# Expert blocks of a table: gathers four blocks ahead in place of six, pairs five in place of seven, the addition ahead of the gather

## The chip, the cores and the metric

The kernel runs on one core of a Trainium2 chip. The metric is the device time of one execution in microseconds (us). Three runs of the kernel before took 1760.51, 1768.58 and 1772.11 us; their median, 1768.58 us, is the time before.

The core has five engines that run side by side and meet by semaphores: PE (TensorE, the products), DVE (VectorE), ACT (ScalarE), POOL (GpSimd) and SP (SyncE). Here SP issues plain transfers, and POOL issues indirect ones: it gathers rows by a list of row numbers, and adds rows to rows of memory by such a list.

## The reference

Three residual layers on x, which is 16 batches x 128 tokens x 512: a cross attention on a context of 2048 rows, a self attention of 16 heads, and a mixture of experts. The change lies in the last one. Each of the 2048 tokens goes to the 4 best of 32 experts, and an expert takes up to 1024 pairs of token and weight:

```python
weights, indices = jax.lax.top_k(scores, TOP_K)          # 4 of 32
for e in range(E):
    pos = jnp.nonzero(pair_expert == e, size=C, fill_value=P)[0]
    ...
    out = swiglu(xf[tok], W1[e], W2[e], W3[e]) * w[:, None]
    y = y.at[tok].add(out)
z = swiglu(xf, Ws1, Ws2, Ws3)
return (y + z).reshape(B, S, D)
```

swiglu(x) is silu(x W1) * (x W3), times W2, with 512 x 256 and 256 x 512 weights for each expert, all in fp32.

## The kernel before

Three phases follow one another: `cross_attention`, `self_attention_and_routing` (it also writes the shared part z and the residual to `out`, and the list of pairs to `pair_of_slot`), and `experts`, the only one that changes. A product in fp32 is three products of rounded halves: hi x hi, hi x lo, lo x hi (`product`, L81 to L83). ACT makes the high halves (L1861), DVE the low ones (L1990).

**Blocks.** A block is 128 pairs of one expert. Every expert has two kept blocks, whatever it got: 64 blocks (STATIC), numbered j = 2e and 2e+1. Pairs beyond 256 of an expert go into blocks of a table, numbered n = 0, 1, ... (j = 64 + n), that are worked out on the chip; each engine reads the number of them, `used`, and runs a loop over the table in pairs of blocks (`turns_of_table`). In this input 14 are used. A kept pair of blocks shares one load of weights of 1536 KB; in the table each block loads its own.

**What one block passes through.** Its list of pairs (row number and weight): for the kept blocks loaded once, for a table block a load of 1 KB by SP (`fetch_pair`, L1757). Its rows are gathered by POOL into xg (L1807), 128 rows of 2 KB. PE transposes them (`turn_x`, L2070), multiplies by W1 and W3 (`go_up`), transposes the result of swiglu's first part (`turn_h`, L2086), and multiplies by W2 (`go_down`). ACT writes y with the weight of the pair (`y_out`, L1895). POOL adds y to the rows of `out` (L1810); additions that may meet the same row are held apart by a wait for the ones before to land.

**The order by hand.** Each engine runs its own program in order. In step j, PE does `turn_x(j+3)`, `go_up(j+2)`, `turn_h(j+1)`, `go_down(j)`; ACT and DVE follow the same offsets, and ACT ends its step with `y_out(j)`. On POOL the constant AHEAD (6) says how many blocks the gathers are ahead of the additions, in both stages: in the kept loop, for expert e, gathers of 2e+AHEAD and 2e+AHEAD+1, then a wait for all earlier additions, then the additions of 2e and 2e+1; in the table's loop, for block n, the gather of n+AHEAD (it waits for its pair to have landed), then the addition of n (it waits for y of n and the landing of addition n-1).

SP's step n of the table loads the weights of block n+4 into a ring of four (L1763, once DVE has made the last low half of the block that held the place), then waits until addition n-1 has landed (L1780), then loads the pairs of block n+7 into a ring of eight (ROWS), where n-1 had its place.

Of the kernel before, what the change touches and what calls it, by code (L numbers as in the profile page):

```python
# [49 lines left out]
def grant(eng, *tallies):  # L50

    for t in tallies:
        if t.credit:
            eng.sem_inc(t.sem, t.credit)
# [736 lines left out]
STATIC = 2 * E  # L791
# [9 lines left out]
ROWS = 2 * RING  # L801
# [852 lines left out]
def experts(nc, normed, pair_of_slot, W_expert, expert_count, ident_in, before_in, out):  # L1654
# [3 lines left out]
    OVER = FAR_EACH // P  # L1658
    W13 = KD * 2 * HE
    W2 = KH * D  # L1660
    AHEAD = 6
    with ExitStack() as stack:
        m = Memory(nc, stack, "ex")
        w_raw = m.sb("w_raw", [P, RING, W13 + W2])
# [49 lines left out]
        pair_landed = [m.sem(f"pair_landed{u}") for u in range(ROWS)]  # L1714
        gathered = [m.sem(f"gathered{u}") for u in range(ROWS)]
        added = m.sem("added")
# [17 lines left out]
        def turns_of_table(eng, step):  # L1734

            used = eng.value_load(table[0:1, 2 * TABLE:2 * TABLE + 1], min_val=0, max_val=NBLOCKS)
            with eng.Fori(0, TURNS) as i:
                for pair in range(0, ROWS, 2):
                    with eng.If(i * ROWS + pair < used):
                        for u in (pair, pair + 1):  # L1740
                            step(i * ROWS + u, u, i)
            return used

        @block.sync
        def _(sp):
            sp.dma_start(near_pair[:].rearrange("p n two -> p (n two)"), pair_of_slot[0:FAR].rearrange("(p n) two -> p (n two)", p=P)).then_inc(near_landed, 16)
            sp.dma_start(ident[:], ident_in).then_inc(const_landed, 16)
            sp.dma_start(before[:], before_in).then_inc(const_landed, 16)
            for v in range(RING):
                sp.dma_start(w_raw[:, v, :], W_expert[v]).then_inc(weights_landed[v], 16)  # L1750

            def table_row(n):
                return sp.value_load(table[0:1, bass.ds(n, 1)], min_val=0, max_val=NONE)  # L1753

            def fetch_pair(n, u):
                rows = pair_of_slot[bass.ds(table_row(n), P), :]
                sp.dma_start(far_pair[:, u, :], rows).then_inc(pair_landed[u], 16)  # L1757

            def fetch_weights(n, s):
                expert = sp.value_load(table[0:1, bass.ds(n + TABLE, 1)], min_val=0, max_val=E - 1)  # L1760
                sp.wait_ge(w2_lo_done.sem, w2_lo_done.value(n, E - RING + 1))
                sp.nop(nofuse=True)
                sp.dma_start(w_raw[:, s, :], W_expert[bass.ds(expert, 1)].rearrange("one p n -> p (one n)")).then_inc(weights_landed[s], 16)  # L1763

            sp.wait_ge(table_steps, 16)
            for n in range(ROWS - 1):
                fetch_pair(n, n)
            with sp.Fori(0, E // RING - 1) as i:
                for s in range(RING):
                    sp.wait_ge(w2_lo_done.sem, w2_lo_done.value(i * RING + s, 1))  # L1770
                    sp.nop(nofuse=True)
                    sp.dma_start(w_raw[:, s, :], W_expert[bass.ds(i * RING + (RING + s), 1)].rearrange("one p n -> p (one n)")).then_inc(weights_landed[s], 16)
            for n in range(RING):
                fetch_weights(n, n)

            def step(n, u, i):
                fetch_weights(n + RING, u % RING)

                sp.wait_ge(added, n * 16 + 16 * STATIC)
                sp.nop(nofuse=True)  # L1780
                fetch_pair(n + ROWS - 1, (u + ROWS - 1) % ROWS)

            used = turns_of_table(sp, step)

            pairs = (used + 1) // 2
            sp.wait_ge(added, pairs * 32 + 16 * STATIC)
            sp.nop(nofuse=True)
            for s in range(RING):
                sp.wait_ge(weights_landed[s], (pairs * 2 + (2 * RING - 1 - s)) // RING * 16 + 16 * (E // RING))
                sp.nop(nofuse=True)  # L1790
            for u in range(ROWS):
                sp.wait_ge(gathered[u], (pairs * 2 + (AHEAD + ROWS - 1 - u)) // ROWS * 16 + 16 * (STATIC // ROWS))
                sp.nop(nofuse=True)
                sp.wait_ge(pair_landed[u], (pairs * 2 + (2 * ROWS - 2 - u)) // ROWS * 16)
                sp.nop(nofuse=True)

        @block.gpsimd
        def _(pool):
            nc.gpsimd.memset(ones[:], 1.0)
            nc.gpsimd.iota(thresholds[:], pattern=[[P, OVER]], base=KEPT, channel_multiplier=0, allow_small_or_imprecise_dtypes=True)  # L1800
            nc.gpsimd.iota(expert_id[:], pattern=[[0, 1]], base=0, channel_multiplier=1, allow_small_or_imprecise_dtypes=True)
            nc.gpsimd.iota(expert_row[:], pattern=[[0, 1]], base=FAR, channel_multiplier=FAR_EACH, allow_small_or_imprecise_dtypes=True)
            nc.gpsimd.iota(block_id[:], pattern=[[1, TABLE]], base=0, channel_multiplier=0, allow_small_or_imprecise_dtypes=True)
            nc.gpsimd.iota(block_row[:], pattern=[[P, TABLE]], base=0, channel_multiplier=0, allow_small_or_imprecise_dtypes=True).then_inc(setup, 1)

            def gather(u, pairs):
                pool.indirect_dma_start(xg[:, u, :], None, normed, bass.IndirectOffsetOnAxis(ap=pairs, axis=0)).then_inc(gathered[u], 16)  # L1807

            def add_to_tokens(u, pairs):
                pool.indirect_dma_start(out, bass.IndirectOffsetOnAxis(ap=pairs, axis=0), y[:, u, :], None, compute_op=ALU.add).then_inc(added, 16)  # L1810

            def gather_kept(j, u):
                pool.wait_ge(turned.sem, turned.value(j, 1 - ROWS))
                pool.nop(nofuse=True)
                gather(u, near_pair[:, j, 0:1])

            def gather_far(n, u, landed):
                pool.wait_ge(turned.sem, turned.value(n, STATIC + 1 - ROWS))
                pool.wait_ge(pair_landed[u], landed)
                pool.nop(nofuse=True)  # L1820
                gather(u, far_pair[:, u, 0:1])

            def add_kept(j):
                pool.wait_ge(y_done.sem, y_done.value(j, 1))
                pool.nop(nofuse=True)
                add_to_tokens(j % ROWS, near_pair[:, j, 0:1])

            def add_far(n, u):
                pool.wait_ge(y_done.sem, y_done.value(n, STATIC + 1))
                pool.wait_ge(added, n * 16 + 16 * STATIC)  # L1830
                pool.nop(nofuse=True)
                add_to_tokens(u, far_pair[:, u, 0:1])

            grant(pool, turned)
            pool.wait_ge(near_landed, 16)
            for j in range(AHEAD):
                gather_kept(j, j)
            for e in range(E):
                for j in (2 * e + AHEAD, 2 * e + AHEAD + 1):
                    if j < STATIC:  # L1840
                        gather_kept(j, j % ROWS)
                    else:
                        gather_far(j - STATIC, j % ROWS, 16)

                if e:
                    pool.wait_ge(added, 32 * e)
                add_kept(2 * e)
                add_kept(2 * e + 1)

            def step(n, u, i):  # L1850
                a = (u + AHEAD) % ROWS
                gather_far(n + AHEAD, a, i * 16 + 16 * ((u + AHEAD) // ROWS + 1))
                add_far(n, u)

            pool.wait_ge(table_steps, 16)
            turns_of_table(pool, step)

        @block.scalar
# [283 lines left out]
def build(nc, x, ctx_rows, ctx_cols, w_cq, w_c, w_q, b_cq, b_c, b_q, W_lT, b_l, W_qkT, W_vT, W_g, W_s13, W_s2, W_expert,  # L2142
          ident, before, out):
    x1 = nc.dram_tensor("x1_rows", (B, P, D), F32).ap()
    normed = nc.dram_tensor("normed_rows", (ROWS_OUT, D), F32).ap()
    pair_of_slot = nc.dram_tensor("pair_of_slot", (SLOTS, 2), I32).ap()
    cross_attention(nc, x, ctx_rows, ctx_cols, w_cq, w_c, w_q, b_cq, b_c, b_q, W_lT, b_l, ident, x1)
    with ExitStack() as stack:
        expert_count = stack.enter_context(nc.sbuf_tensor("expert_count", [P, E], F32))
        self_attention_and_routing(nc, x1, W_qkT, W_vT, W_g, W_s13, W_s2, ident, before, normed, out, pair_of_slot, expert_count)  # L2150
        experts(nc, normed, pair_of_slot, W_expert, expert_count, ident, before, out)
# [49 lines left out]
```

## Time and profile before

| | us |
|---|---|
| median of three runs | 1768.58 |
| the profiled execution | 1773.39 |
| its span, first to last instruction | 1771.6 |
| PE busy | 1554.1 (88%) |
| DVE busy | 1092.5 (62%) |
| ACT busy | 919.2 (52%) |
| POOL busy | 485.2 (27%) |
| mean granted clock of PE | 0.918 |

Times within the trace count from the first instruction. The expert phase starts at about 1283 us. A row of a timeline has the start, the duration, the engine, the line, what is written from what is read, and in brackets how long the engine had been idle and what ended that. For the indirect transfers, POOL's duration is the issue alone; the time to landing is told by the view of transfers. The granted clock is the share of 2.4 GHz that PE was given.

### The profile page before, as it was taken

What the parts mean: (1) busy time and instruction counts of PE and PEld (TensorE: products, weight loads), DVE (VectorE), ACT (ScalarE), POOL (GpSimd) and SP (SyncE); (2) the same over time, 40 slices, a digit from 0 to 9 for tenths busy, and PEclk for the clock granted to TensorE, in tenths of its full rate; (3) what the DMA queues carried; (4) which work ended last, traced back from release to release, by engine and by line L of the source; (5) the groups of instructions that cost most, each with busy time, mean ns of one, the idle gap of its engine ahead of it and who ended that gap; (6) DMA issues with size and microseconds to landing.
All of it is one profiled execution on the core that took longest, in us unless ns stands there. A gap on an engine that the chain in (4) does not pass through costs nothing. (4 is left out here: it accounts for less than half of the span.)

```text
span 1771.6 us, 25670 instructions
## 1 busy us (share of the span) xinstructions
PE 1554.1 (88%) x7228; PEld 1246.1 (70%) x7228; DVE 1092.5 (62%) x1667; ACT 919.2 (52%) x1590; POOL 485.2 (27%) x424
## 2 busy tenths in 40 slices
PE   3899999999999993979988987997769999999764
PEld 3677777877777772766776776776657877777553
DVE  5788788788888853455344344433356777777654
ACT  5676777676767742341251152242036666666553
POOL 0111221111112202000400400310326666666442
PEclk8899999999999995978978988987879999999877
DMA  7766666766666634210111111010078999999866
GB/s 242 246 232 227 216 217 227 240 235 228 231 222 211 226 124 159 83 60 7 42 36 36 48 36 36 32 40 25 26 270 243 254 270 260 273 251 274 248 206 193
DMA packets 101759, 298.14 MB, mean 168 GB/s; under 512 B 16881, under 2 KB 34290, under 8 KB 94546
## 3 DMA queue, kind: packets, MB, share of 16 engines
q1 hardware_dynamic: 81714, 255.06, 42.2%
q0 software_dynamic: 20000, 42.55, 11.3%
q8 instruction: 19, 0.31, 0.1%
q14 instruction: 26, 0.21, 0.0%
HBM read 254.77 MB, written 34.41 MB: 163 GB/s over the span
## 5 line engine op out<-in xcount | busy, mean ns | idle before, releaser
L506 DVE TENSOR_TENSOR xa_ctx_lo<-xa_raw,xa_ctx_hi 128x1024 fp32r<-128x1024 f32 x256 | 338.2, 1347 | 59.5 <-ACT xa_ctx_hi L358 58.7
L358 ACT ACTIVATE xa_ctx_hi<-xa_raw 128x1024 fp32r<-128x1024 f32 x256 | 265.6, 1059 | 136.4 <-DMA xa_raw<-ctx_cols 62.1
L1990 DVE TENSOR_TENSOR ex_w_lo<-ex_w_raw,ex_w_hi 128x1024 fp32r<-128x1024 f32 (+1 forms) x96 | 169.6, 1769 | 85.6 <-ACT ex_w_hi L1861 83.8
L81 PE MATMUL ex_up<-ex_w_hi,ex_xT_hi 128*128 128x512 f32 x320 | 141.8, 443 | 37.1 <-DVE ex_w_lo L1990 34.6
L1861 ACT ACTIVATE ex_w_hi<-ex_w_raw 128x1024 fp32r<-128x1024 f32 (+1 forms) x96 | 143.3, 1496 | 45.6 <-DMA ex_w_raw<-W_expert 45.6
L1810 POOL DMA_INDIRECT out<-ex_y,ex_near_pair x64 | 135.0, 2109 | 113.0 <-ACT ex_y L1895 50.8
L82 PE MATMUL ex_up<-ex_w_lo,ex_xT_hi 128*128 128x512 f32 x320 | 133.8, 418 | 0.0
L83 PE MATMUL ex_up<-ex_w_hi,ex_xT_lo 128*128 128x512 f32 x320 | 133.5, 417 | 0.0
L308 POOL TENSOR_TENSOR xa_var_eps<-xa_mean_var,xa_eps_pow 128x1 f32<-128x1 f32 x16 | 3.0, 190 | 469.4 <-DVE xa_mean_var L525 469.4
L1046 POOL TENSOR_TENSOR sa_var_eps<-sa_mean_var,sa_eps_pow 128x1 f32<-128x1 f32 x32 | 6.1, 190 | 418.5 <-DVE sa_mean_var L1236 418.5
L81 PE MATMUL xa_scores<-xa_ctx_hi,xa_cw_hi 128*128 128x512 f32 x256 | 102.8, 402 | 7.2 <-DVE xa_cw_lo L506 7.2
L81 PE MATMUL xa_summed<-xa_ctx_hi,xa_probsT_hi 128*128 128x512 f32 x256 | 107.2, 419 | 0.3
L81 PEld LDWEIGHTS ex_up<-ex_w_hi,ex_xT_hi 128*128 128x128 f32 x320 | 65.0, 203 | 52.4 <-issue 40.2
L82 PE MATMUL xa_summed<-xa_ctx_lo,xa_probsT_hi 128*128 128x512 f32 x256 | 101.1, 395 | 0.0
L83 PE MATMUL xa_summed<-xa_ctx_hi,xa_probsT_lo 128*128 128x512 f32 x256 | 101.1, 395 | 0.0
L82 PE MATMUL xa_scores<-xa_ctx_lo,xa_cw_hi 128*128 128x512 f32 x256 | 100.9, 394 | 0.0
L83 PE MATMUL xa_scores<-xa_ctx_hi,xa_cw_lo 128*128 128x512 f32 x256 | 100.5, 393 | 0.0
L1127 ACT ACTIVATE sa_probs<-sa_scores,sa_neg_max 128x128 f32<-128x128 f32 x256 | 73.4, 381 | 37.9 <-DVE sa_neg_max L1259 37.9
L1990 DVE TENSOR_TENSOR ex_xT_lo<-ex_turn,ex_xT_hi 128x512 fp32r<-128x512 f32 x81 | 55.6, 686 | 58.5 <-ACT ex_xT_hi L1861 58.5
L1259 DVE TENSOR_REDUCE sa_neg_max<-sa_scores 128x4 f32<-128x512 f32 x64 | 43.7, 688 | 66.3 <-PE sa_scores L83 65.4
L1533 PEld LDWEIGHTS sa_work<-sa_v,sa_probsT 128*128 128x128 f32 x512 | 77.2, 231 | 10.5 <-ACT sa_probsT L1088 8.6
L1807 POOL DMA_INDIRECT ex_xg<-normed_rows,ex_near_pair x64 | 75.9, 1186 | 22.1 <-issue 18.9
(300 smaller groups left out, 3918.6 us busy)
## 6 DMA issues: line engine op xcount, KB each, us to landing
ex_w_raw<-W_expert SPq DMA_DIRECT2D x50, 1536.0 KB, 9.1
xa_raw<-ctx_cols SPq DMA_DIRECT2D x128, 512.0 KB, 4.5
xa_raw<-ctx_rows SPq DMA_DIRECT2D x128, 512.0 KB, 4.4
out<-sa_acc SPq DMA_DIRECT2D x18, 256.0 KB, 2.0
xa_x_in<-x SPq DMA_DIRECT2D x16, 256.0 KB, 5.4
xa_raw<-W_lT SPq DMA_DIRECT2D x8, 512.0 KB, 4.6
x_rows<-xa_x SPq DMA_DIRECT2D x16, 256.0 KB, 5.2
normed_rows<-sa_xn_second SPq DMA_DIRECT2D x16, 256.0 KB, 2.0
```

Source lines behind the costliest of these rows:

```text
L81: nc.tensor.matmul(out, sh, mh, start=first, stop=False)
L82: nc.tensor.matmul(out, sh, ml, start=False, stop=False)
L83: return nc.tensor.matmul(out, sl, mh, start=False, stop=last)
L358: return nc.scalar.activation(out, src, ACT.Copy)
L506: return V.tensor_tensor(out, raw, hi.bitcast(F32), ALU.subtract)
L1127: last = nc.scalar.activation(probs[:, h, :], S[:, c, r * P:(r + 1) * P], ACT.Exp, bias=neg_max[:, h:h + 1])
L1259: V.tensor_reduce(neg_max[:, 4 * c:4 * c + 4], S[:, c, :].rearrange("p (r n) -> p r n", n=P), AX.X, ALU.max, negate=True).then_inc(max_don ...
L1533: last = nc.tensor.matmul(work[h // 8][:, (h % 8) * VW:(h % 8 + 1) * VW], probsT[:, h, :], v[:, j, h, :], start=True, stop=True)
L1807: pool.indirect_dma_start(xg[:, u, :], None, normed, bass.IndirectOffsetOnAxis(ap=pairs, axis=0)).then_inc(gathered[u], 16)
L1810: pool.indirect_dma_start(out, bass.IndirectOffsetOnAxis(ap=pairs, axis=0), y[:, u, :], None, compute_op=ALU.add).then_inc(added, 16)
L1861: return nc.scalar.activation(out, src, ACT.Copy)
L1990: return V.tensor_tensor(out, raw, hi.bitcast(F32), ALU.subtract)
```

## The change

In `experts` alone: AHEAD becomes 4 and a new constant LEAD is 5; SP's first loads of pairs are five and not seven; SP's wait in step n of the table is for addition n-3 (n-2 where u is 1) and not n-1, and the pairs that it then loads are of block n+5; the final waits count accordingly; and in POOL's table step the addition of n comes before the gather, which is of block n+4. The text of the kept loop is unchanged, but it uses AHEAD too.

```diff
-    AHEAD = 6
+
+    AHEAD, LEAD = 4, 5
...
             sp.wait_ge(table_steps, 16)
-            for n in range(ROWS - 1):
+            for n in range(LEAD):
                 fetch_pair(n, n)
...
             def step(n, u, i):
                 fetch_weights(n + RING, u % RING)
 
-                sp.wait_ge(added, n * 16 + 16 * STATIC)
+
+                sp.wait_ge(added, n * 16 + 16 * (STATIC + LEAD + 1 - ROWS + (u == 1)))
                 sp.nop(nofuse=True)
-                fetch_pair(n + ROWS - 1, (u + ROWS - 1) % ROWS)
+                fetch_pair(n + LEAD, (u + LEAD) % ROWS)
...
-                sp.wait_ge(pair_landed[u], (pairs * 2 + (2 * ROWS - 2 - u)) // ROWS * 16)
+                sp.wait_ge(pair_landed[u], (pairs * 2 + (LEAD + ROWS - 1 - u)) // ROWS * 16)
...
             def step(n, u, i):
                 a = (u + AHEAD) % ROWS
+                add_far(n, u)
                 gather_far(n + AHEAD, a, i * 16 + 16 * ((u + AHEAD) // ROWS + 1))
-                add_far(n, u)
```

## Rows read from the trace of the kernel before

**Rows 1.** Busy time by stretch (kept, table): PE, PEld, DVE, ACT, POOL; clock, DMA share, GB/s.
```profile
1324.80:1638.10 313.30, 306.20 (x1493) 245.89 (x1492) 221.85 (x312) 201.97 (x312) 208.45 (x125) 0.99 0.94 261
1638.10:1760.50 122.40, 82.74 (x324) 64.14 (x322) 71.88 (x84) 62.09 (x83) 48.64 (x29) 0.84 0.76 234
```
**Rows 2.** The chain of waits, a link of the kept stage: start, us, what.
```profile
1508.20 6.75 DMA out<-ex_y,ex_near_pair
```
**Rows 3.** Waits from 1630 us on, and SP's own: us, times, longest.
```profile
ACT ex_w_hi L1861 <- DMA ex_w_raw<-W_expert: 45.6, 12, 8.3
...
POOL out L1810 <- DMA out<-ex_y,ex_far_pair: 35.7, 10, 5.5
...
SPq L1780 <- DMA out<-ex_y,ex_far_pair: 79.4, 13, 10.0
```
**Rows 4.** POOL's timeline, kept stage: additions (L1810) and a gather (L1807).
```profile
1324.80 1.56 POOL L1810 DMA_INDIRECT out<-ex_y,ex_near_pair  x1 [3.23 <-ACT ex_y L1895]
1326.66 2.82 POOL L1807 DMA_INDIRECT ex_xg<-normed_rows,ex_near_pair  x1 [0.30 <-issue]
...
1367.63 1.59 POOL L1810 DMA_INDIRECT out<-ex_y,ex_near_pair  x1 [2.19 <-ACT ex_y L1895]
...
1626.90 1.58 POOL L1810 DMA_INDIRECT out<-ex_y,ex_near_pair  x1 [0.31 <-issue]
```
**Rows 5.** Gathers issued at 1326.66, 1369.52, 1628.79, 1639.96 and 1622.20: us to landing.
```profile
ex_xg<-normed_rows,ex_near_pair POOLq DMA_INDIRECT x1, 5.8
ex_xg<-normed_rows,ex_near_pair POOLq DMA_INDIRECT x1, 5.2
ex_xg<-normed_rows,ex_far_pair POOLq DMA_INDIRECT x1, 7.4
ex_xg<-normed_rows,ex_far_pair POOLq DMA_INDIRECT x1, 5.1
ex_xg<-normed_rows,ex_far_pair POOLq DMA_INDIRECT x1, 3.8
```
**Rows 6.** POOL's timeline: last kept addition, first and last of the table's 14.
```profile
1638.06 1.59 POOL L1810 DMA_INDIRECT out<-ex_y,ex_near_pair  x1 [0.30 <-issue]
1639.96 1.01 POOL L1807 DMA_INDIRECT ex_xg<-normed_rows,ex_far_pair  x1 [0.30 <-issue]
1645.23 3.61 POOL L1810 DMA_INDIRECT out<-ex_y,ex_far_pair  x1 [4.26 <-DMA out<-ex_y,ex_near_pair]
...
1760.42 1.56 POOL L1810 DMA_INDIRECT out<-ex_y,ex_far_pair  x1 [2.96 <-DMA out<-ex_y,ex_far_pair]
```
**Rows 7.** Timelines of PE and ACT: transposes that open a step, y that ends it.
```profile
1359.33 0.72 PE L2070 MATMUL ex_turn<-ex_ident,ex_xg 128*128 128x128 f32 x4 [2.07 <-DMA ex_xg<-normed_rows,ex_near_pair]
...
1366.13 0.69 ACT L1895 ACTIVATE ex_y<-ex_down,ex_near_pair 128x512 f32<-128x512 f32 x1 [1.01 <-PE ex_down L83]
...
1509.17 0.66 PE L2070 MATMUL ex_turn<-ex_ident,ex_xg 128*128 128x128 f32 x4 [0.33 <-DMA ex_xg<-normed_rows,ex_near_pair]
...
1514.39 0.69 ACT L1895 ACTIVATE ex_y<-ex_down,ex_near_pair 128x512 f32<-128x512 f32 x1 [0.97 <-PE ex_down L83]
```
**Rows 8.** Busy time by stretch within the step of 1359.33; columns as in rows 1.
```profile
1359.30:1363.20 3.90, 3.87 (x12) 3.16 (x13) 1.91 (x2) 1.54 (x2) 0.61 (x1) 0.56 0.94 242
1363.20:1365.80 2.60, 2.60 (x13) 2.00 (x12) 0.89 (x3) 0.66 (x2) 1.62 (x1) 1.00 0.69 205
```
**Rows 9.** PE's timeline, two neighbours within the step of 1359.33.
```profile
1360.27 0.63 PE L82 MATMUL ex_up<-ex_w_lo,ex_xT_hi 128*128 128x512 f32 x1
1360.70 0.63 PE L83 MATMUL ex_up<-ex_w_hi,ex_xT_lo 128*128 128x512 f32 x1
```
**Rows 10.** Additions issued at 1638.06, 1677.57 and 1708.92: us to landing.
```profile
out<-ex_y,ex_near_pair POOLq DMA_INDIRECT x1, 6.4
out<-ex_y,ex_far_pair POOLq DMA_INDIRECT x1, 9.6
out<-ex_y,ex_far_pair POOLq DMA_INDIRECT x1, 4.5
```

## The prediction

> **What bounds the kernel now.** I read the busy time by stretch, the chain of waits, the waits of the last stretch, and then the timelines of POOL, PE and ACT around single blocks. The change touches the expert phase alone, the last quarter of the span.
>
> The expert phase has two stages. The kept stage (64 blocks, two per expert) is the stretch from 1324.80, where the addition of block 1 is issued, to 1638.10, just behind the issue of that of block 63: 313.3 us for 62 blocks, which is 31 pairs of 10.1 us. The reader sees PE busy for 306.2 of them, at a granted clock of 0.99 [rows 1]. The chain nevertheless runs over additions, one link of this kind to a pair of blocks: that of 1508.20 takes 6.75 us to land [rows 2]. Both limits lie close together; a block takes PE 4.9 us (306.2 over 62).
>
> The table stage has 14 blocks; from the addition of block 63 to the last of theirs are 122.4 us, 8.7 a block, and PE is busy for 82.7 of them [rows 1]. The waits there name three that hang together [rows 3]: an addition waits for the landing of the one before (35.7 us), SP waits for the same landing before it goes on to the next weights (79.4 us), so ACT waits for weights (45.6 us) and PE behind it.
>
> **What the code asks for.** In step j, PE starts with the transposes of block j+3 and ends with the down product of block j; ACT then writes y of block j, and POOL adds it. All of it is in order. So addition j can't be issued before gather j+3 has landed.
> - Before, table stage: gather n+6 is issued in POOL's step n, ahead of addition n. Gather j+3 thus stands ahead of addition j-3: two whole steps of slack.
> - After, table stage: gather n+4 is issued behind addition n. Addition n+1 needs y of n+1, that needs PE's step n+1, and that begins with the transposes of n+4. So addition n, gather n+4, step n+1 and addition n+1 form a ring of one block, with nothing beside it.
> - AHEAD is also the constant of the kept loop, whose order isn't changed. There gather 2e+4 now stands behind addition 2e-1 and is needed first in step 2e+1, whose y is added as 2e+1: a ring of one pair. Before, it was gather 2e+6, needed in step 2e+3, so the same ring had two pairs of time (20.2 us).
>
> **The ring's terms.**
> - Addition to landing of the gather behind it. Four second additions of a kept pair were issued 0.8 us behind their y, as all will be in the ring; the rows have three, at 1324.80, 1367.63 and 1626.90 (the fourth lies between them). A gather is issued 1.9 us later, as at 1326.66 [rows 4], and lands 5.8, 5.2 and 7.4 us after that [rows 5]: 7.7, 7.1 and 9.3 us. The gather of 1326.66 took 2.82 us to issue. With one of 1.01 us, behind the addition at 1638.06 [rows 6], it is 1.9 + 5.1 [rows 5] = 7.0 us. Bounds 7.0 and 9.3; I take 7.7, the row of the stage's start, where the transfers are least crowded, as they will be at a slower pace.
> - Landing to the end of y. At full clock the transposes start at 1509.17 and y ends at 1514.39 + 0.69 = 1515.08: 5.9 us [rows 7]. After a wait of 2.07 us they start at 1359.33 and y ends at 1366.13 + 0.69 = 1366.82: 7.5 us [rows 7]; the granted clock was 0.56 up to 1363.20 and 1.00 behind it [rows 8], the lower level (1.2 GHz) and then the higher (2.4 GHz). In the ring PE waits longer than that: of a 16 us pair it works 6.5 + 4.9 (two steps) and waits 4.6. So 7.5 us; bounds 5.9 and 7.5.
> - End of y to addition: y ends at 1366.82, the addition starts at 1367.63: 0.8 us [rows 4, 7].
>
> Sum: 7.7 + 7.5 + 0.8 = **16.0 us** for a pair in the kept stage and for a single block in the table stage.
>
> **The change part by part.**
> - Kept stage: 31 x (16.0 - 10.1) = +183 us. Bounds: 13.7 us (7.0 + 5.9 + 0.8) gives +112, 17.6 us (9.3 + 7.5 + 0.8) gives +233.
> - Table stage: the first addition there still follows the landing of block 63's, 7.2 us as now (1638.06 to 1645.23 [rows 6]); its y needs only gather 67, issued with 66. Then 13 x 16.0 = 208 us. 215 in place of the 122.4 up to 1760.42 [rows 6]: +93 us. Lower bound 13.7 us a block: +63. Upper: every block loads weights, and an addition behind a weight load took 9.6 us to land [rows 10]; with a gather landing 0.6 us behind its addition (1639.96 + 5.1 against 1638.06 + 6.4 [rows 5, 6, 10]) that is 10.2 + 7.5 + 0.8 = 18.5 us: +125. I take the middle: SP will issue weights some 4 us ahead of the addition, so they are mostly through.
> - Tail: the last gather lands 7.7 us after the last addition and not 4.5 as the addition does (1.9 + 5.8 against the 4.5 of an addition without weights ahead [rows 10]): +3 us.
> - SP's wait on the addition moves back two blocks (one where u is 1). It takes SP's 79.4 us of waits [rows 3] off the weights, and with it ACT's 45.6 us. Worth up to 45.6 us by itself; here nothing, since PE stands at the transposes before it gets to the weights. Its cover is the ring; without the ring it would be a gain (a rival below).
> - Pairs five ahead: gather n+4 takes a pair that SP fetched in step n-1, once addition n-4 (or n-3) had landed. At 16 us a block that is long done. The waits of gathers for their pairs go; nothing of that was on the path of the ring. Two loads fewer at the phase's start: nothing, the far gathers come 300 us later.
> - POOL's two instructions of a step change places. The addition no longer waits behind a gather whose pair is late; the landing of the addition before, for which it waits now (35.7 us [rows 3]), comes some 7 us before it is asked for.
>
> 183 + 93 + 3 = +279 us. The profiled execution took 1773.4 us, 1.8 over its span and 4.8 over the median of the runs (1768.6), so 2052 for such an execution and **2047 us** for the median.
>
> A rule that would change the first term: the Trainium skill, DMA: Bandwidth & Descriptors, Anatomy of one DMA, puts a transfer issued from GpSimd at about 2.0 us plus its bytes at 436 GB/s. For a gather of 256 KB that is an estimate of 2.6 us, where the rows have 5.1 to 7.4; by it the ring would take 1.9 + 2.6 + 7.5 + 0.8 = 12.8 us and the sum would be 31 x 2.7 + (7.2 + 13 x 12.8 - 122.4) = +135 us. Behind an addition the trace doesn't agree with it.
>
> **Rivals.**
> - *Light transfers.* At the slower pace the queues are emptier, and the gather lands in 3.8 us, the quickest of its stretch [rows 5]. 1.9 + 3.8 + 5.9 + 0.8 = 12.4 us: kept 31 x 2.3 = +71, table 7.2 + 161 - 122.4 = +46: 1886 us. For it: DMA's share falls from 0.94. Against: that gather came second, with no addition right ahead of it. The rule just named, of the Trainium skill's page DMA: Bandwidth & Descriptors, points this way.
> - *PE stays slow.* With 4.6 to 9 us of waiting in 16, the clock stays at the lower level for the whole step: 18 products 0.43 us apart, as at 1360.27 and 1360.70 [rows 9], and 0.9 us of transposes make 8.6 us, y at 9.7 us. 18.2 us: +251 and +121: 2144 us. Against: in [rows 8] it rose after 3.9 us.
> - *Table stage only.* The kept stage would hide its gathers: +93 + 3, 1864 us. It needs a ring under 10.1 us, where the lowest bounds give 13.7.
> - *Not slower.* The freed SP decides: weights come early, ACT's 45.6 us of waits vanish, the table stage falls to 14 additions of 4.5 us [rows 10] and some 0.8 between: 122 falls to about 74 us, 1720 us. It decides only if the gather is no part of the ring, that is if it lands within 8.7 - 5.9 - 0.8 = 2.0 us of its addition's start. No row has less than 5.7.
>
> **How the numbers follow.** Forecast 0.74, light transfers 0.09, PE slow 0.09, table stage only 0.05, not slower 0.03. The forecast's bounds are 1768.6 + 112 + 63 + 2 = 1946 and 1768.6 + 233 + 125 + 3 = 2130. With PE slow taken in, the range is 1940 to 2150, and 0.17 lies outside. Over 1% (about 18 us, what a measurement here can tell from no change): faster 0.03, within 0.01, slower 0.96.
>
> **What would show it.** Right: in both stages the transposes wait for gathers, some 5 us a pair and 9 us a table block; POOL's additions follow their y by 0.8 us; ACT no longer waits for weights; PE's busy share of the kept stage falls from 98% to about 70%, the granted clock with it. Wrong: kept pairs still 10.1 us apart (the ring isn't closed as I read it), or gathers landing under 5 us (first term), or y 5.9 us after the transposes in spite of the waits (second term).

## The result and the profile after

The changed kernel takes 2023.36 us (median of four runs, 2019.91 to 2026.23) where the kernel before takes 1766.76 us (four runs): ratio 1.1475, interval 1.143 to 1.152. It is 257 us slower; forecast were 279.

Its page, first line, and the busy time of the two stages (columns as in rows 1; bounds are again the additions of block 1, block 63 and the last one):

```profile
span 2024.4 us, 25654 instructions
...
1318.50:1811.00 492.50, 371.51 (x1488) 292.41 (x1487) 223.91 (x311) 203.69 (x311) 215.50 (x125) 0.83 0.65 168
1811.00:2013.00 202.00, 95.80 (x330) 73.80 (x328) 74.12 (x84) 65.23 (x84) 35.05 (x28) 0.73 0.49 137
```

Against [rows 1]: the kept stage went from 313.3 to 492.5 us, the table stage from 122.4 to 202.0. That is +179.2 and +79.6. The expert phase began 6.3 us earlier in this execution (the first bound, 1318.5 against 1324.8, in phases that the change leaves alone) and the end lies 0.3 us further behind the last addition. 179.2 + 79.6 - 6.3 + 0.3 = 252.8 us, the difference of the spans. PE's busy share of the kept stage fell from 98% to 75%, its granted clock from 0.99 to 0.83, and DMA's share from 0.94 to 0.65: every engine has less to do at a time, so no engine became the bound.

The waits of the kept stage, then those of the table stage (us, times, longest; line numbers are two higher than before):

```profile
POOL out L1812 <- ACT ex_y L1897: 261.5, 31, 26.3
...
PE ex_turn L2072 <- DMA ex_xg<-normed_rows,ex_near_pair: 113.0, 29, 4.1
...
POOL out L1812 <- ACT ex_y L1897: 167.2, 14, 13.3
...
PE ex_turn L2072 <- DMA ex_xg<-normed_rows,ex_far_pair: 104.4, 13, 9.8
```

The additions of the table now wait for y, and none but the first for the landing of the one before. The row of ACT that waited for weights [rows 3] is gone. PE waits at the transposes, 13 times of 14, for 8 us each.

One turn of each ring, in the timelines of POOL, PE and ACT, the kept stage first:

```profile
1398.02 1.58 POOL L1812 DMA_INDIRECT out<-ex_y,ex_near_pair  x1 [8.21 <-ACT ex_y L1897]
1399.90 2.81 POOL L1809 DMA_INDIRECT ex_xg<-normed_rows,ex_near_pair  x1 [0.31 <-issue]
...
1405.12 1.11 PE L2072 MATMUL ex_turn<-ex_ident,ex_xg 128*128 128x128 f32 x4 [3.88 <-DMA ex_xg<-normed_rows,ex_near_pair]
...
1413.06 0.69 ACT L1897 ACTIVATE ex_y<-ex_down,ex_near_pair 128x512 f32<-128x512 f32 x1 [0.99 <-PE ex_down L83]
...
1414.55 1.59 POOL L1812 DMA_INDIRECT out<-ex_y,ex_near_pair  x1 [8.64 <-ACT ex_y L1897]
...
1907.17 1.56 POOL L1812 DMA_INDIRECT out<-ex_y,ex_far_pair  x1 [11.62 <-ACT ex_y L1897]
1909.03 1.01 POOL L1809 DMA_INDIRECT ex_xg<-normed_rows,ex_far_pair  x1 [0.30 <-issue]
...
1913.33 1.12 PE L2072 MATMUL ex_turn<-ex_ident,ex_xg 128*128 128x128 f32 x4 [7.83 <-DMA ex_xg<-normed_rows,ex_far_pair]
...
1919.93 0.69 ACT L1897 ACTIVATE ex_y<-ex_down,ex_far_pair 128x512 f32<-128x512 f32 x1 [1.01 <-PE ex_down L83]
...
1921.48 1.56 POOL L1812 DMA_INDIRECT out<-ex_y,ex_far_pair  x1 [11.44 <-ACT ex_y L1897]
```

Read downward, each row starts when the one above lets it: addition, gather, landing, transposes, y, next addition. In the kept stage 7.1 + 8.6 + 0.8 = 16.5 us for this pair (a mean of 492.4 / 31 = 15.9); in the table stage 6.2 + 7.3 + 0.8 = 14.3 us for this block (a mean of 15.0 over the last 12). The chain of waits of the changed kernel says the same in its own words (start, us, what):

```profile
1399.90 5.17 DMA ex_xg<-normed_rows,ex_near_pair
1405.07 0.04 issue
1405.12 1.11 PE ex_turn L2072 x4
...
1413.06 0.70 ACT ex_y L1897
...
1416.44 5.24 DMA ex_xg<-normed_rows,ex_near_pair
```

The links of [rows 2], which are landings of additions, have given way to landings of gathers.

### The profile page after: what moved, and what is told of

Same layout as the page of the kernel before. It is cut to its first block and busy times, and to the rows that moved or that the text cites. A ratio compares the mean times of both kernels' runs of the same rounds, so it can differ in the third digit from the quotient of the medians.

```text
span 2024.4 us, 25654 instructions
## 1 busy us (share of the span) xinstructions
PE 1625.9 (80%) x7228; PEld 1297.1 (64%) x7228; DVE 1096.7 (54%) x1667; ACT 924.6 (46%) x1590; POOL 477.8 (24%) x422
## 5 line engine op out<-in xcount | busy, mean ns | idle before, releaser
L2072 PE MATMUL ex_turn<-ex_ident,ex_xg 128*128 128x128 f32 x324 | 72.2, 364 | 231.7 <-DMA ex_xg<-normed_rows,ex_near_pair 119.3
L2072 PEld LDWEIGHTS ex_turn<-ex_ident,ex_xg 128*128 128x128 f32 x324 | 50.3, 184 | 256.8 <-DMA ex_xg<-normed_rows,ex_near_pair 133.0
L1863 ACT ACTIVATE ex_xT_hi<-ex_turn 128x512 fp32r<-128x512 f32 x81 | 48.2, 595 | 274.2 <-PE ex_turn L2072 274.1
L81 PE MATMUL ex_up<-ex_w_hi,ex_xT_hi 128*128 128x512 f32 x320 | 168.6, 527 | 2.4 <-issue 2.4
L1812 POOL DMA_INDIRECT out<-ex_y,ex_near_pair x64 | 102.3, 1599 | 287.6 <-ACT ex_y L1897 269.7
L82 PE MATMUL ex_up<-ex_w_lo,ex_xT_hi 128*128 128x512 f32 x320 | 156.4, 489 | 0.0
L83 PE MATMUL ex_up<-ex_w_hi,ex_xT_lo 128*128 128x512 f32 x320 | 152.6, 477 | 0.0
L1809 POOL DMA_INDIRECT ex_xg<-normed_rows,ex_near_pair x64 | 114.5, 1789 | 21.7 <-issue 11.9
L81 PEld LDWEIGHTS ex_up<-ex_w_hi,ex_xT_hi 128*128 128x128 f32 x320 | 81.7, 255 | 19.3 <-issue 2.7
```

Of the source, the lines that this page charges most:

```text
L81: nc.tensor.matmul(out, sh, mh, start=first, stop=False)
L82: nc.tensor.matmul(out, sh, ml, start=False, stop=False)
L83: return nc.tensor.matmul(out, sl, mh, start=False, stop=last)
L1863: return nc.scalar.activation(out, src, ACT.Copy)
L2072: last = nc.tensor.transpose(turn[u % 2][:, k * P:(k + 1) * P], xg[:, u, k * P:(k + 1) * P], ident[:])
```

## The experiments

The theory: the gather's place in POOL's order closes a ring (addition, gather, step of PE, addition), one pair long in the kept stage and one block long in the table. Rivals: the order of addition and gather costs by itself; the shorter lead of the pairs, or SP's moved wait, costs; the transfers or the lower clock are what is long. In all of them the kernel before ran beside, with medians of 1758 to 1761 us; a ratio is taken against that, with a 95% interval in brackets. A stage's time is from addition to addition, as above.

### One stage at a time

The table as changed, the kept loop as before:

```diff
-            for j in range(AHEAD):
+            for j in range(6):
                 gather_kept(j, j)
...
-                for j in (2 * e + AHEAD, 2 * e + AHEAD + 1):
+                for j in (2 * e + 6, 2 * e + 7):
+                    if j >= STATIC + AHEAD:
+                        continue
```

> The table's loop as in the changed kernel (gather four ahead, behind the addition, pairs five ahead), the kept loop's gathers six ahead as before. If the two rings add up, kept pairs stay 10.1 us apart, table blocks are 15.0 us apart as in the changed kernel (180 us for the last 12), and the time is 1767 + 80 = 1847 us (1835 to 1860). If the slowdown came from something common to both stages (SP's earlier loads, say), the kept pairs would be slower here too: above 1900.

Measured: 1853.95 us, ratio 1.0546 (1.0476 to 1.0616). POOL's timeline, additions of blocks 1, 63, 65 and 77:

```profile
1323.18 1.58 POOL L1812 DMA_INDIRECT out<-ex_y,ex_near_pair  x1 [3.22 <-ACT ex_y L1899]
...
1642.59 1.56 POOL L1812 DMA_INDIRECT out<-ex_y,ex_near_pair  x1 [0.30 <-issue]
...
1668.75 1.56 POOL L1812 DMA_INDIRECT out<-ex_y,ex_far_pair  x1 [12.83 <-ACT ex_y L1899]
...
1847.92 1.56 POOL L1812 DMA_INDIRECT out<-ex_y,ex_far_pair  x1 [11.33 <-ACT ex_y L1899]
```

Kept pairs are 319.4 / 31 = 10.3 us apart, table blocks 179.2 / 12 = 14.9 us.

The kept loop as changed, the table as before:

```diff
-            for j in range(AHEAD):
+            for j in range(4):
...
-                for j in (2 * e + AHEAD, 2 * e + AHEAD + 1):
+                for j in (2 * e + 4, 2 * e + 5):
...
+            for n in (4, 5):
+                gather_far(n, n, 16)
             pool.wait_ge(table_steps, 16)
```

> The kept loop's gathers four ahead, the table's loop as before (gather six ahead and ahead of the addition, pairs seven ahead; gathers of table blocks 4 and 5 follow the kept loop). If the two rings add up: kept pairs 15.9 us apart, table stage about 122 us, 1767 + 179 = 1946 us (1930 to 1965). If the order of addition and gather were the cause, the kept loop, whose order is unchanged, would keep its 10.1 us: 1767.

Measured: 1940.22 us, ratio 1.1037 (1.0968 to 1.1105). Additions of blocks 1, 63 and 77:

```profile
1318.04 1.59 POOL L1810 DMA_INDIRECT out<-ex_y,ex_near_pair  x1 [3.23 <-ACT ex_y L1897]
...
1806.59 1.58 POOL L1810 DMA_INDIRECT out<-ex_y,ex_near_pair  x1 [8.59 <-ACT ex_y L1897]
...
1920.89 1.57 POOL L1810 DMA_INDIRECT out<-ex_y,ex_far_pair  x1 [3.84 <-DMA out<-ex_y,ex_far_pair]
```

Kept pairs 488.6 / 31 = 15.8 us, table 114.3 us. The table's loop is that of the kernel before, whose profiled execution took 122.4 us for it: one execution gives this stage's time, and the +79.6 above, to some 8 us only. The two runs lie 93 and 180 us over the kernel before, 273 together where the whole change has 257: the parts add up roughly, and no run shows where the 16 us come from. Each stage has its own ring, and each ring appears where its edit stands and nowhere else. The larger part of the loss is in the stage whose text the change doesn't touch.

### The order alone

```diff
-                gather_far(n + AHEAD, a, i * 16 + 16 * ((u + AHEAD) // ROWS + 1))
                 add_far(n, u)
+                gather_far(n + AHEAD, a, i * 16 + 16 * ((u + AHEAD) // ROWS + 1))
```

> The kernel before with one edit: in the table's loop the addition is issued ahead of the gather (still six ahead, pairs seven ahead). By the ring, addition n, gather n+6 and step n+3 make three blocks of some 15 us in all, 5 us a block, under the 8.7 of now: no change, or a few us less since the addition no longer stands behind a gather whose pair is late: 1750 to 1775. If the order itself costs (the gather queued behind the addition), the table stage grows as in the changed kernel: about 1847.

Measured: 1757.46 us, ratio 0.9984 (0.9956 to 1.0012): no change. Its table stage took 112.2 us in the profiled execution. With six ahead, an addition ahead of the gather costs nothing. The opposite edit, the changed kernel with its gather put first again (lead still four), tells what the order does when the lead is short:

> The changed kernel, but with the gather ahead of the addition in the table's loop again (gathers four, pairs five ahead). The table's ring then has two blocks: addition n-1, gather n+4, step n+1, addition n+1. The run with gathers five ahead showed 18.0 us for such a ring of two, 9.0 a block: the 14 blocks take some 128 us in place of 202, so 2017 - 74 = 1943 us (1930 to 1965); the kept pairs stay at 15.9 us. If the order doesn't matter at a lead of four: 2017.

Measured: 1960.67 us, ratio 1.1137 (1.1057 to 1.1218). From block 63's addition to the last:

```profile
1809.86 1.59 POOL L1812 DMA_INDIRECT out<-ex_y,ex_near_pair  x1 [8.63 <-ACT ex_y L1897]
...
1946.90 1.56 POOL L1812 DMA_INDIRECT out<-ex_y,ex_far_pair  x1 [11.15 <-ACT ex_y L1897]
```

137.0 us in place of 202.0 (some 128 were expected). The order is worth one block of lead: 65 us here, nothing where the lead is long enough.

### One block more of lead

The changed kernel with `AHEAD, LEAD = 5, 6` (and SP's stricter wait where u is 0):

> The changed kernel with gathers five ahead and pairs six ahead (SP waits for addition n-2). By the ring the table has two blocks for 15 us (7.5 a block) and SP's weights come earlier than before, so 7.5 to 8.7 a block; kept: gather 2e+5 is needed one step later, and addition 2e-1 to 2e+3 takes 7.1 + 4.9 + 5.9 + 0.8 = 18.7 us for two pairs, under 20.2. So 1750 to 1770, the cost of the change gone with one block of lead. If latency grows in proportion to the lead (no threshold), about half of the +257 us is left: 1890.

Measured: 1776.68 us, ratio 1.0085 (1.005 to 1.0119). One block of lead takes off 94% of the loss, so the loss doesn't follow the lead in proportion; but the time is 0.85% over the kernel before and lies above the range that I gave. In the table the ring still binds: PE waits for seven gathers, 42.1 us in all. The ring of two blocks takes 18.0 us (additions of blocks 65, 67, ... 77 at 1663.79 to 1771.57: 107.8 / 6), not 15. That left open what makes the same ring longer. The transfers of the table stage, us to landing (median), of the changed kernel:

```profile
ex_w_raw<-W_expert SPq DMA_DIRECT2D x13, 1536.0 KB, 6.5
out<-ex_y,ex_far_pair POOLq DMA_INDIRECT x14, 4.8
...
ex_xg<-normed_rows,ex_far_pair POOLq DMA_INDIRECT x13, 4.2
```

and of the kernel with five ahead:

```profile
ex_w_raw<-W_expert SPq DMA_DIRECT2D x13, 1536.0 KB, 8.0
out<-ex_y,ex_far_pair POOLq DMA_INDIRECT x13, 5.0
...
ex_xg<-normed_rows,ex_far_pair POOLq DMA_INDIRECT x13, 5.4
...
ex_xg<-normed_rows,ex_far_pair POOLq DMA_INDIRECT x1, 9.1
```

(the last row is the one gather of 1692.99). Gathers land later where a weight load comes every 9 us. To see whether it is the weights, the next run has the table's weight loads carry 16 columns of 3072:

```diff
-                sp.dma_start(w_raw[:, s, :], W_expert[bass.ds(expert, 1)]...
+                sp.dma_start(w_raw[:, s, 0:16], W_expert[bass.ds(expert, 1), :, 0:16]...
```

> As the run with gathers five ahead behind the addition, but the table's weight loads carry 16 columns of 3072 (the table blocks then work on wrong weights; this run is for its time alone). It tests what crowds the first term. If weights in flight ahead of a gather make the difference between 18.0 us for the table's ring of two blocks and the 15.0 us of the changed kernel's ring of one, the ring falls to about 15 us, 7.5 a block: 14 x 1.4 = 20 us less than 1777, so 1757 (1745 to 1765), with gathers landing in 4 to 5 us. If the gather's landing is long for another reason (the additions themselves, DVE), it stays at 18.0 and 1777.

Measured: 1744.6 us, ratio 0.9892 (0.9853 to 0.9932). Additions of blocks 65 and 77:

```profile
1651.43 1.57 POOL L1812 DMA_INDIRECT out<-ex_y,ex_far_pair  x1 [4.37 <-ACT ex_y L1897]
...
1737.37 1.56 POOL L1812 DMA_INDIRECT out<-ex_y,ex_far_pair  x1 [4.17 <-ACT ex_y L1897]
```

85.9 / 6 = 14.3 us for two blocks. So the weights in flight are the difference, 3.7 us of the ring of 18.0. It lies in the gathers on the ring's path: in the chain of waits those of the run with five ahead land in 7.5 to 9.1 us (mean of five 8.2), those of the run with light weights in 4.2 to 5.6 (mean of six 4.5). The ring's length isn't a constant: weight loads that come every 9 us make its gathers land later than those that come every 15 us.

### The pairs and SP's wait

The changed kernel with pairs seven ahead and SP's wait for addition n-1, as before:

```diff
-    AHEAD, LEAD = 4, 5
+    AHEAD, LEAD = 4, 7
...
-                sp.wait_ge(added, n * 16 + 16 * (STATIC + LEAD + 1 - ROWS + (u == 1)))
+                sp.wait_ge(added, n * 16 + 16 * (STATIC + LEAD + 1 - ROWS))
```

> The changed kernel, but pairs loaded seven ahead and SP waiting for addition n-1 as before; gathers four ahead, behind the addition. By the ring neither SP's wait nor the pairs' lead is on the path: 2017 us (2005 to 2030), the changed kernel's time. If the shorter lead of the pairs were part of the slowdown, it would be faster than 2000; if SP's later weights came to bind, slower than 2035.

Measured: 2030.69 us (2027.37 and 2034.01), ratio 1.1535 (1.145 to 1.162), just above the range I gave. Its stages are those of the changed kernel: 489.7 us kept (1328.91 to 1818.62), 202.1 table (to 2020.75). The surplus stands ahead of the experts: block 1's addition came at 1328.91 and not at 1318.53. The pairs' lead and SP's wait are off the path.

### The clock

The changed kernel, with PE doing transposes of the identity while it waits for the gather:

```diff
             def turn_x(j, u, landed, warm=0):
-                pe.wait_ge(gathered[u], landed)
                 pe.wait_ge(xT_lo_done.sem, xT_lo_done.value(j, -1))
+                for k in range(warm):
+                    nc.tensor.transpose(turn[u % 2][:, 0:P], ident[:], ident[:])
+                pe.wait_ge(gathered[u], landed)
```

> The changed kernel, with PE doing transposes of the identity into the bank of the next transposes while it waits for the gather (24 in odd kept steps, 48 in each table step; they change no result). By the theory the second term, landing to the end of y, was long (7.3 to 8.6 us) because PE started at the lower clock; kept busy it should fall toward 5.9, so kept pairs to some 14 us and table blocks to some 13.2: 31 x 1.9 + 13 x 1.8 = 82 us less, 1935 us (1915 to 1960). If the clock isn't the cause (ACT or DVE hold y back), 2017 or more.

Measured: 1953.05 us, ratio 1.1094 (1.1014 to 1.1174). Busy time by stretch, kept and table:

```profile
1318.00:1746.50 428.50, 389.16 (x2240) 326.16 (x2239) 224.04 (x311) 203.32 (x310) 215.41 (x125) 1.00 0.75 192
1746.50:1939.00 192.50, 155.49 (x994) 136.94 (x992) 74.16 (x84) 65.04 (x84) 35.07 (x28) 0.92 0.50 144
```

At a granted clock of 1.00 a kept pair takes 428.4 / 31 = 13.8 us, 2.1 less than the changed kernel. One turn of it, in the chain of waits (start, us, what):

```profile
1400.87 0.39 POOL out L1812
...
1408.09 0.66 PE ex_turn L2074 x4
...
1413.30 0.70 ACT ex_y L1897
```

Addition to landing is 7.2 us as before; landing to the end of y is 5.9, the size at full clock in [rows 7]. So some 2 us of a kept turn are PE's start at the lower level. In the table stage the transposes run out before the gather lands (0.92), and a block takes 14.0, which is 1.0 less and not the 1.8 expected. The ring itself stays: 13.8 is not 10.1.

### Two tries at a better version

With the table's gathers five ahead and still ahead of the addition, pairs six ahead, the kept loop untouched (so SP waits for an addition one block older):

> The kernel before (kept gathers six ahead), with the table's gathers five ahead and still ahead of the addition, pairs six ahead, SP waiting for addition n-2 (n-1 where u is 0). The table's ring has three blocks for some 18.7 us, 6.2 a block, so it doesn't bind; SP's weights come up to one addition earlier. If early weights are worth something, the table stage falls from 122 us toward 105: 1743 us (1735 to 1755). If the landing of additions sets the pace all the same, no change: 1760.

Measured: 1757.93 us, ratio 0.9991 (0.9962 to 1.002). No change. With gathers six ahead, the addition first, and the loads of pairs moved from SP to POOL, so that SP waits for no addition at all (against the run with the order alone; SP's wait and its loads of pairs, not shown, go):

```diff
                 add_far(n, u)
+                fetch_pair(n + ROWS - 1, (u + ROWS - 1) % ROWS)
                 gather_far(n + AHEAD, a, i * 16 + 16 * ((u + AHEAD) // ROWS + 1))
```

> A try at a better version: gathers six ahead as before, the table's addition ahead of its gather, and the loads of pairs (seven ahead) moved from SP to POOL, right behind an addition, whose wait they share; SP then loads the table's weights without any wait for an addition. If SP's wait (79.4 us) and the weights it delays (45.6 us) are what holds the table stage, it falls from 112 us in the run with the order alone toward 14 x 6.2 = 87: 1733 us (1725 to 1745). If the additions' landing holds it, weights that come earlier only lengthen that landing: 1757, no change.

Measured: 1757.93 us, ratio 0.9984 (0.9951 to 1.0016). No change either, and the reason is in two rows of its waits (table stage: us, times, longest) and an addition with its y:

```profile
POOL out L1797 <- DMA out<-ex_y,ex_far_pair: 40.9, 11, 7.1
...
ACT ex_w_hi L1857 <- DMA ex_w_raw<-W_expert: 0.2, 1, 0.2
...
1697.69 0.69 ACT L1891 ACTIVATE ex_y<-ex_down,ex_far_pair 128x512 f32<-128x512 f32 x1 [1.00 <-DMA out<-ex_y,ex_far_pair]
...
1707.79 2.32 POOL L1797 DMA_INDIRECT out<-ex_y,ex_far_pair  x1 [5.10 <-DMA out<-ex_y,ex_far_pair]
```

ACT's waits for weights are 0.2 us, where the run with the order alone has 39.3. This y is ready 9 us before its addition, and 11 of the 14 additions wait for the one before to land. An addition takes 7.1 us to land (median), as there (7.0), and from the first to the last of the table's additions are 104.5 us against 105.8. Weights that come early don't help this chain of additions. No version here with full weight loads beats the kernel before.

## Why the prediction was right, and where its sizes were off

**The mechanism** came out in both stages: PE waits at the transposes, 3.9 us a pair and 8.0 us a table block (forecast were some 5 and 9), the additions follow y by 0.8 to 0.9 us, and the waits of SP and ACT in [rows 3] are gone. PE's busy share of the kept stage fell to 75%, not to 70%. One of the signs that I had named for an error did come: the gathers of the table landed in 4.2 us, under 5, which stood for a wrong first term. The runs with one stage changed show each ring alone, and the run with one block more of lead removes nearly all of the loss, as a ring has it and a cost per instruction would not.

**First term, addition to landing: too long.** I took 7.7 us. Measured 7.1 in the kept stage (1398.02 to 1405.07) and 6.2 in the table (1907.17 to 1913.33). I had weighed the crowding of the kernel before only within its own rows; at the slower pace an addition lands in 4.8 us and a gather in 4.2 behind it, as they do in the table of the run with light weights:

```profile
out<-ex_y,ex_far_pair POOLq DMA_INDIRECT x11, 4.7
...
ex_xg<-normed_rows,ex_far_pair POOLq DMA_INDIRECT x11, 4.3
```

(the view of transfers of that run, table stage, median us to landing). In the kept stage the gather's issue still takes 2.81 us and not 1.0, since it meets DVE's low half:

```profile
1399.54 2.29 DVE L1992 TENSOR_TENSOR ex_w_lo<-ex_w_raw,ex_w_hi 128x2048 fp32r<-128x2048 f32 x1 [1.12 <-ACT ex_w_hi L1863]
```

The issue that starts at 1399.90 ends 0.88 us after this row does, nearly a usual issue's length; in the table stage, where DVE has nothing to do while a gather is issued, all 13 issues take 1.0 us. The Trainium skill, SBUF — State Buffer, Who interferes with whom, has a DVE instruction with two inputs in SBUF contend with a GpSimd instruction that reads SBUF; the trace agrees. The estimate of 2.6 us for the gather, from the Trainium skill, DMA: Bandwidth & Descriptors, Anatomy of one DMA, doesn't hold even in the table of the changed kernel, with 4.2 us.

**Second term, landing to the end of y: too short.** I took 7.5 us from the one step in [rows 7] that followed a wait. The mean over the turns is 15.9 - 7.1 - 0.8 = 8.0 us, and the step of 1405.12 took 8.6. Busy time by stretch in that step (the granted clock is third from last):

```profile
1405.10:1410.50 5.40, 5.38 (x15) 4.42 (x16) 1.92 (x2) 1.55 (x2) 0.81 (x1) 0.50 0.55 94
1410.50:1412.80 2.30, 2.30 (x11) 1.70 (x11) 0.93 (x3) 0.66 (x2) 0.00 (x0) 0.87 0.78 294
```

PE stayed at the lower level (1.2 GHz) for at least 5.4 us, where [rows 8] had 3.9 at most. One step had stood for all.

**The sums.** Kept: the two errors cancel, 15.9 us against 16.0, +179 against +183; that the sum fits this closely is luck. Table: 202 against 215, 13 us too dear. Of these 1.6 lie in the first addition (5.6 us behind block 63's, not 7.2, since that landed in 4.8 us) and 1.0 in each of the last 12 blocks (15.0 against 16.0: some -1.5 in the first term, +0.5 in the second). The tail of +3 us was not there: +0.3.

**SP's freed wait: wrongly priced.** I gave it up to 45.6 us without the ring, and a rival of 1720 us on it. The two tries at a better version free SP (the second wholly) where no ring binds, and neither gains. In the second the weights no longer come late, yet an addition takes 7.1 us to land and not the 4.5 that the rival counted on: the weights' lateness stood beside the chain of additions, not on it. As far as these two runs show, the price was nothing, and the rival's time would not have come even without the ring.

**Light transfers**, the rival at 1886 us, was right that the transfers would be lighter, but by 0.6 us (kept) and 1.5 us (table) and not by 2.0; its second term, 5.9 us, was 8.0 in the kept stage.

## What to carry to other kernels

A lead counted in blocks is worth the number of whole turns that it leaves between the transfer and its use; count on the engine that issues it what stands ahead of it, and who must have finished for that to go. Where that comes to one turn, the latencies add up in full, whatever the engines' busy shares; one block more may be nearly enough, as here, since the ring then spans two blocks. Look for a constant's other uses before judging an edit by its place: two thirds of this loss came from a loop whose text was not edited.

## What the runs showed of the hardware

- The time for which PE stays at the lower clock behind a wait differs from step to step: at most 3.9 us in [rows 8], at least 5.4 us in the step above; in the two turns shown, y ended 7.3 and 8.6 us after the landing. Work on PE during the wait (transposes of a constant) kept the granted clock of the kept stage at 1.00 and took 2.1 us off each pair.
- A gather of 128 rows of 2 KB behind an addition of as many landed in 4.3 us (median) where the weight loads were light, and took up to 9.1 us where a load of 1536 KB came every 9 us.
- An indirect gather whose issue began while DVE made a low half of 128x2048 (2.29 us) took 2.8 us to issue, against 1.0 us where DVE had nothing to do.
